# First attention of a two-layer perceiver: two preparations moved from VectorE and ScalarE to GpSimd, and the row maximum taken in two passes

## The diff under test

The padded queries (`a_qpad`, before on VectorE) and both parts of the value columns (`pair_hi` on ScalarE, `pair_lo` on VectorE) are computed by GpSimd, in a loop of its own. Padded queries are made as soon as the scores that used the old ones are done, one place ahead of the value columns in GpSimd's order. The maximum over 2048 columns was taken in passes of 1024, 512 and 512 columns, the second starting when bank 2 was done; it is now taken in two passes of 1024 columns, the second starting when bank 3 is done and masked.

```diff
@@ -103,7 +103,7 @@
         junk = sb("junk", [P, BANK], F32, early)
         g_hi = sb("g_hi", [P, 2, DC, D + 2], F32R, early)
         g_lo = sb("g_lo", [P, 2, DC, D + 2], F32R, early)
-        part_max = sb("part_max", [P, 2, 3], F32, early)
+        part_max = sb("part_max", [P, 2, 2], F32, early)
         sum_all = sb("sum_all", [P, 2, 1], F32, early)
         kb_sq = sb("kb_sq", [P, 2], F32, early)
         kb_sq_all = sb("kb_sq_all", [P, 2], F32, early)
@@ -438,6 +438,41 @@
                 gp.tensor_scalar(ctx_t[:, b, MIXED, :], ctx_t[:, b, MIXED, :], m_rest[:, 0:1], None, ALU.mult
                                  ).then_inc(s.c_masked, 1)
 
+            def a_qpad(b, k, i):
+
+                if i:
+                    pool.wait_ge(s.scores_ready, 2 * (HEADS * b + 2 * i - 2 + k) + 2)
+                gp.tensor_scalar(qpad[:, k, :, :], h_split[:, k, :, b * P:(b + 1) * P].bitcast(F32),
+                                 quarter[:, i:i + 1], None, ALU.mult).then_inc(s.qpad_ready, 1)
+
+            def a_pair(b, i):
+
+                def halves(t):
+                    return t.rearrange("p t (k d) -> p t k d", k=2)
+
+                if b or i:
+                    pool.wait_ge(s.pv_done, HPC * b + i)
+                pair = ctx_t[:, b, :, :].rearrange("p t (k n) -> p t k n", k=2)[:, :, :, i * HD:(i + 1) * HD]
+                gp.tensor_copy(halves(c_pair[:, :, 0:2 * HD]), pair).then_inc(s.c_pair_hi, 1)
+                pool.wait_ge(s.c_pair_hi, HPC * b + i + 1)
+                gp.tensor_tensor(halves(c_pair[:, :, 2 * HD:4 * HD]), pair, halves(c_pair[:, :, 0:2 * HD]).bitcast(F32),
+                                 ALU.subtract).then_inc(s.c_pair_ready, 1)
+
+            pool.wait_ge(s.split_ready, 1)
+            for b in range(B):
+                if b:
+                    pool.wait_ge(s.scores_ready, 2 * HEADS * b)
+                for k in range(2):
+                    a_qpad(b, k, 0)
+                pool.wait_ge((s.ctx_in0, s.ctx_in1)[b], 80)
+                a_pair(b, 0)
+                a_qpad(b, 0, 1)
+                for i in range(1, HPC):
+                    a_qpad(b, 1, i)
+                    if i + 1 < HPC:
+                        a_qpad(b, 0, i + 1)
+                    a_pair(b, i)
+
             def split_lo(b):
                 for g in range(NG):
                     tiles = slice(4 * g, 4 * g + 4)
@@ -648,7 +683,7 @@
                     cols = slice(j * BANK, (j + 1) * BANK)
                     m = split_mm(ps[:, cols], qpad[:, k, 0, :], qpad[:, k, 1, :],
                                  kT_hi[b][:, k, cols], kT_lo[b][:, k, cols], start=True, stop=True)
-                    if j:
+                    if j % 2:
                         m.then_inc(s.scores_ready, 1)
 
                 def a_turn(u, step, first):
@@ -1185,14 +1220,6 @@
                         sc.activation(probs[:, cols], ps[:, cols], ACT.Exp, bias=neg_max[:, k, 0:1],
                                       accum_out=row_sum[:, k, half:half + 1]).then_inc(s.probs_ready, 1)
 
-                def pair_hi(i, first):
-
-                    if not first:
-                        act.wait_ge(s.pv_done, HPC * b + i)
-                    sc.activation(c_pair[:, :, 0:2 * HD].rearrange("p t (k d) -> p t k d", k=2),
-                                  ctx_t[:, b, :, :].rearrange("p t (k n) -> p t k n", k=2)[:, :, :, bass.ds(i * HD, HD)],
-                                  ACT.Copy).then_inc(s.c_pair_hi, 1)
-
                 def a_copy_pt(u, k, step):
                     act.wait_ge(s.pt_psum, NG * u + step + 1)
                     sc.activation(aT_p_hi[:, 4 * step:4 * step + 4, k, :],
@@ -1217,11 +1244,8 @@
                             copy_sums(i - 1)
                         if nxt:
                             a_exp(u + 1, 1 - k, (1,))
-                        if k == 0 and not first:
-                            pair_hi(i, False)
 
                 a_exp(HEADS * b, 0, range(2), first=b == 0)
-                pair_hi(0, b == 0)
                 a_body(0, first=True)
                 with act.Fori(1, HPC - 1) as i:
                     a_body(i)
@@ -1502,35 +1526,21 @@
                         v.scalar_tensor_tensor(k_ms[:, b, j:j + 1], z[:, D:D + 1], 2.0, k_ms[:, b, j:j + 1],
                                                ALU.mult, ALU.add).then_inc(s.z_read, 1)
 
-                def a_qpad(k, hh):
-
-
-                    v.tensor_scalar(qpad[:, k, :, :], h_split[:, k, :, b * P:(b + 1) * P].bitcast(F32),
-                                    quarter[:, bass.ds(hh, 1)], None, ALU.mult).then_inc(s.qpad_ready, 1)
-
                 def a_max(u, k, part):
 
-                    dve.wait_ge(s.scores_ready, 3 * u + part + 1)
-                    if part == 2:
+                    dve.wait_ge(s.scores_ready, 2 * u + part + 1)
+                    if part == 1:
 
                         v.memset(mark[:], 0.0)
                         v.copy_predicated(ps[:, MASK_AT:TXT], future[:].bitcast(U32), fill[:]).then_inc(s.masked, 1)
                         dve.wait_ge(s.masked, u + 1)
-                    cols = (slice(0, 2 * BANK), slice(2 * BANK, 3 * BANK), slice(3 * BANK, KEYS))[part]
+                    cols = slice(part * 2 * BANK, (part + 1) * 2 * BANK)
                     v.tensor_reduce(part_max[:, k, part:part + 1], ps[:, cols], X_AXIS, ALU.max
                                     ).then_inc(s.part_max, 1)
-                    if part == 2:
-                        dve.wait_ge(s.part_max, 3 * u + 3)
+                    if part == 1:
+                        dve.wait_ge(s.part_max, 2 * u + 2)
                         v.tensor_reduce(neg_max[:, k, 0:1], part_max[:, k, :], X_AXIS, ALU.max,
                                         negate=True).then_inc(s.max_ready, 1)
-
-                def pair_lo(i):
-
-                    dve.wait_ge(s.c_pair_hi, HPC * b + i + 1)
-                    v.tensor_tensor(c_pair[:, :, 2 * HD:4 * HD].rearrange("p t (k d) -> p t k d", k=2),
-                                    ctx_t[:, b, :, :].rearrange("p t (k n) -> p t k n", k=2)[:, :, :, bass.ds(i * HD, HD)],
-                                    c_pair[:, :, 0:2 * HD].rearrange("p t (k d) -> p t k d", k=2).bitcast(F32),
-                                    ALU.subtract).then_inc(s.c_pair_ready, 1)
 
                 def a_copy_pt(u, k, step):
                     dve.wait_ge(s.pt_hi, NG * u + step + 1)
@@ -1550,14 +1560,9 @@
                     for k in range(2):
                         u = HEADS * b + 2 * i + k
                         nxt = not (last and k == 1)
-                        if not last:
-                            a_qpad(k, i + 1)
                         if nxt:
                             a_max(u + 1, 1 - k, 1)
-                            a_max(u + 1, 1 - k, 2)
                         for step in range(NG):
-                            if k == 1 and not first and step == 2:
-                                pair_lo(i)
                             if k == 1 and not first and step == 3:
                                 dve.wait_ge(s.inv_ready, HPC * b + i)
                                 add_pair(i - 1)
...
-                for k in range(2):
-                    a_qpad(k, 0)
-                for part in range(3):
+                for part in range(2):
                     a_max(HEADS * b, 0, part)
                 key_norms()
...
-                pair_lo(0)
                 a_max(HEADS * b + 1, 1, 0)
                 a_body(0, first=True)
```

## The computation

```python
HEADS = 16
hd = D // HEADS                       # 256 // 16
qh = q.reshape(B, Sq, HEADS, hd).transpose(0, 2, 1, 3)
kh = k.reshape(B, Sk, HEADS, hd).transpose(0, 2, 1, 3)
vh = v.reshape(B, Sk, HEADS, hd).transpose(0, 2, 1, 3)
scores = jnp.einsum('bhqd,bhkd->bhqk', qh, kh) / math.sqrt(hd)
scores = jnp.where(causal[None, None], scores, MASKED_BIAS)
attn = jax.nn.softmax(scores, axis=-1)
out = jnp.einsum('bhqk,bhkd->bhqd', attn, vh)
...
x = x + _L0_xattn_ref(_layernorm(x, axis=-1), ctx_2048, ctx_2048)   # keys and values are the context itself
```

## Baseline

| | |
|---|---|
| median of three runs | 1069.48 us |
| profiled execution | 1069.24 us, span 1067.5 us |
| busy over the span: PE, DVE, ACT, Pool | 934.0, 604.8, 487.7, 319.4 us |
| busy in 290 to 310 us (first attention): PE, DVE, ACT, Pool | 17.07, 16.80, 11.92, 0.00 us of 20 |
| reciprocal of the row sums of the first pair of batch 0; of its eighth pair | 109.86 us; 221.51 us |
| Pool elsewhere: a multiply of 128x256 by a column; a subtraction of 128x1024 | 0.934 us; 2.378 us |
| VectorE: padded query 128x256; lo value columns 128x512 | 0.348 us; 0.681 us |
| ScalarE: hi value columns 128x512 | 0.628 us |

### One profiled run, no edit

The page is one execution under the profiler, slowest core; times in us unless marked ns, Lnnn a source line. Parts: engine busy times, 40 slices in busy tenths (PEclk is TensorE's granted clock), DMA queues, the critical chain, the costliest instruction groups (busy, mean ns, idle before and its releaser), DMA issues.

```text
span 1067.5 us, 17921 instructions
## 1 busy us (share of the span) xinstructions
PE 934.0 (87%) x6021; PEld 829.9 (78%) x6021; DVE 604.8 (57%) x1498; ACT 487.7 (46%) x841; POOL 319.4 (30%) x598
## 2 busy tenths in 40 slices
PE   4978988988898856677999999999999999999666
PEld 3967777777787644556999999999999999999545
DVE  4248787768878755344555445545455545445444
ACT  3433656543656611136545455445455445455142
POOL 0000000000000000038777677777777774000000
PEclk8999999979999986589999999999999999999887
DMA  4560000000000010031011110111110111000400
GB/s 147 188 206 1 1 0 0 0 1 2 0 0 0 1 72 8 0 153 55 28 46 33 45 34 22 45 44 33 44 34 22 45 44 32 25 5 15 138 1 10
DMA packets 35026, 42.12 MB, mean 39 GB/s; under 512 B 4496, under 2 KB 28848, under 8 KB 34096
## 3 DMA queue, kind: packets, MB, share of 16 engines
q1 hardware_dynamic: 30768, 32.77, 9.9%
q0 software_dynamic: 1920, 4.72, 1.4%
q10 hardware_dynamic: 2304, 4.20, 1.0%
HBM read 33.53 MB, written 8.14 MB: 39 GB/s over the span
## 4 chain that ended last, share of the span: by engine, by line
PE 49%; DVE 2%; DMA 1%; SPq 0%; ACT 0%; issue 0%; DVEq 0%
PE ps_output L529 6%; PE ps_output L530 6%; PE ps_output L531 6%; PE ps_scores L531 5%; PE ps_scores L530 5%; PE ps_scores L529 5%; PE ps_transposed L902 5%; PE ps_misc L834 2%; PE ps_misc L937 2%; PE ps_misc L927 1%; PE ps_misc L946 1%; DMA bias<-in_L_attn_bo_dram 1%; PE ps_transposed L841 0%; PE ps_scores L1057 0%; PE ps_transposed L1045 0%; PE ps_transposed L1035 0%
## 5 line engine op out<-in xcount | busy, mean ns | idle before, releaser
L529 PE MATMUL ps_output<-c_hi,pT_hi 128*128 128x256 f32 x512 | 151.8, 296 | 0.1
L530 PE MATMUL ps_output<-c_hi,pT_lo 128*128 128x256 f32 x512 | 144.5, 282 | 0.0
L531 PE MATMUL ps_output<-c_lo,pT_hi 128*128 128x256 f32 x512 | 144.2, 282 | 0.0
L1198 ACT ACTIVATE aT_p_hi<-ps_transposed 128x512 fp32r<-128x512 f32 x128 | 71.6, 596 | 119.3 <-PE ps_transposed L661 119.1
L529 PE MATMUL ps_scores<-kT_hi,f_hi 128*128 128x512 f32 (+1 forms) x320 | 116.3, 364 | 1.3 <-DVE scores L1722 1.1
L438 POOL TENSOR_SCALAR ctx_t<-ctx_t,m_rest 128x256 f32<-128x256 f32 x2 | 1.9, 934 | 376.3 <-DVE x_resid L1546 376.3
L531 PE MATMUL ps_scores<-kT_lo,f_hi 128*128 128x512 f32 (+1 forms) x320 | 112.3, 351 | 0.0
L530 PE MATMUL ps_scores<-kT_hi,f_lo 128*128 128x512 f32 (+1 forms) x320 | 112.2, 351 | 0.0
L1538 DVE TENSOR_TENSOR aT_p_lo<-ps_transposed,aT_p_hi 128x512 fp32r<-128x512 f32 x128 | 83.6, 686 | 29.1 <-ACT aT_p_hi L1198 29.0
L529 PEld LDWEIGHTS ps_output<-c_hi,pT_hi 128*128 128x128 f32 x512 | 96.8, 189 | 1.0 <-issue 0.3
L530 PEld LDWEIGHTS ps_output<-c_hi,pT_lo 128*128 128x128 f32 x512 | 96.3, 188 | 0.8
(11 more groups left out here) (334 smaller groups left out, 2245.3 us busy)
## 6 DMA issues: line engine op xcount, KB each, us to landing
scratch_kw<-kst ACTq DMA_DIRECT2D x16, 256.0 KB, 3.6
kwT<-scratch_kw SPq DMA_DIRECT2D x16, 256.0 KB, 2.8
ctx_t<-in_ctx_dram SPq DMA_DIRECT2D x2, 1664.0 KB
gw<-in_L_xattn_k_w_dram SPq DMA_DIRECT2D x8, 256.0 KB, 3.0
gw<-in_L_xattn_ki_w_dram SPq DMA_DIRECT2D x8, 256.0 KB, 4.3
qw<-in_L_xattn_q_w_dram SPq DMA_DIRECT2D x1, 2048.0 KB, 8.0
r_bc<-scratch_r SPq DMA_DIRECT2D x2, 1024.0 KB, 5.8
vw<-in_L_xattn_v_w_dram SPq DMA_DIRECT2D x16, 128.0 KB, 2.2
```

Source lines behind the costliest of these rows:

```text
L529: mm(o, l_hi, r_hi, start=start, stop=False, skip_group_check=not group)
L530: mm(o, l_lo, r_hi, start=False, stop=False, skip_group_check=not group)
L531: return mm(o, l_hi, r_lo, start=False, stop=stop, skip_group_check=not group)
L1198: sc.activation(aT_p_hi[:, 4 * step:4 * step + 4, k, :], tp[:, step % 2, :].rearrange("p (t n) -> p t n", n=P), ACT.Copy).then_inc(s.pt_hi, 1)
```

## On the chip

New time over old: 1.0118, so slower.

The changed kernel takes 1082.17 us (median of five runs, 1078.38 to 1084.94) against 1068.97 us for the kernel before (median of five, 1064.93 to 1072.14). The ratio is 1.0118 with a 95% interval of 1.0091 to 1.0145: about 13 us slower (9.7 to 15.5 us by the interval), outside the range that was given, 1069 to 1081.5 us.

What follows compares the result with a forecast made beforehand. The prediction took TensorE to set the pace in the first attention, with no engine full. Its terms, 8.5 - 1.0 + 0.6 - 1.0 = +7 us, gave 1076.5 us, range 1069 to 1081.5 us.

Steps and rivals of the forecast that it cites:

- The maximum comes 0.53 us later in every turn k=1, 8.5 us in all: First attention, turns k=1: last maximum pass takes 1.22 instead of 0.69 us, delaying lo parts; 16 x 0.53 = 8.5 us more.
- about nothing net: First pair of each batch, turn k=0: as exposed without value products, but more held by VectorE's own work; no net change.
- Hardly any of the work taken off VectorE and ScalarE was on the path: First attention, per pair: two padded queries of 0.35 us, one 0.68 us subtraction, 0.63 us of ScalarE, hardly any on path.
- Pool's work stays off the path, apart from 0.6 us at the first start: Pool's some 5 us per 16 us pair has inputs early enough; first batch waits about 0.6 us longer for Pool's 0.93 us.
- The second batch starts 1.0 us earlier: Start of the second batch: it no longer waits 1.00 us for its padded query.
- the missing lo subtraction ahead of the first pair: Batch starts: the lo subtraction ahead of the first pair is gone, saving up to 0.68 us twice, 1.0 us in the sum.
- If VectorE sets the pace, 1061 us: VectorE's work paces most turns; pairs lose 2 x (0.35 + 0.16) us, half counts; about 1061 us; over 0.5% faster: chance 0.11.

## Looking back

### Why the direction was right and the size wrong

Forecast were 1076.5 us, 7 us more than before, in a range from 1069 to 1081.5 us; measured were 13.2 us more, 1082.17 us. The step that failed is the clock: the forecast added up waits and left TensorE's clock as it was, and the longer wait also sent it to half more often.

**The main cause of the outcome.** The maximum in two passes of 1024 columns makes the kernel slower by itself: put alone into the kernel before, it took 1083.37 us against 1071.77 us (ratio 1.0112, 1.0060 to 1.0163), while the moves to GpSimd alone took 1068.55 us (0.9978, 0.9950 to 1.0005). The second pass can start only after the fourth bank of scores is finished and masked, and then lasts 1.22 us where the last pass of 512 columns lasted 0.69 us. VectorE makes the lo parts of the current head only after it. In the second turn of a pair TensorE has nothing else to do meanwhile, and its wait for the first lo part went from 1.08 to 1.61 us.

**"The maximum comes 0.53 us later in every turn k=1, 8.5 us in all": right, but for the count.** A pair at the full clock went from 16.03 to about 16.61 us, 0.58 us, of which 0.53 us is that wait. The remaining 0.05 us may come from the first turn of a pair, whose last four transposes are held up a little (1.13 instead of 1.04 us for the eight transposes). The forecast counted 16 waits, but the last turn of each batch has no next head and so no maximum in it; its gap stayed as it was (2.08 us before, 2.04 us after). With 14 waits the term is 14 x 0.53 = 7.4 us, or 14 x 0.58 = 8.1 us. With needless products put into the wait, so that TensorE does not stand still, the changed kernel took 1071.76 us and the kernel before 1064.01 us. The difference, 7.75 us, is this term with the small terms of the batch starts in it. In the first turn of the first batch, where the forecast expected about nothing net, TensorE's wait was 1.66 us before and 1.57 us after.

**What the sum lacked: the clock that the longer wait costs.** The prediction added 0.53 us per wait and took TensorE's clock as given. Of the measured 13.2 us only about 8 are the wait; the other 5 or so, 13.2 - 7.75, are more stretches at half the granted clock, most of them 3.4 us long, that come after it. In the trace before, one of the twelve pairs inside the loops was lengthened by 1.5 us through such a stretch; in the trace of the changed kernel four were, 3 x 1.5 = 4.5 us more. With the ends of the two batches TensorE was busy at half clock for 30.4 us of the first attention instead of 19.7 us, and half of the difference, 5.4 us, is the estimated loss. These are single traces. The mean granted clocks that all runs recorded give less: 134.1 us at half clock in the whole changed kernel against 127.9 us, half of which is 3 us. So this part is 3 to 5 us; with the wait's 8 us that fits the measured difference, whose interval is 9.7 to 15.5 us. In the kernel with the two passes alone four of the twelve pairs were again long. That the standing still is behind them was shown by giving TensorE twelve needless products of 256 columns in each of those waits, with VectorE's delay left as it was: pairs stayed at 16.6 us, none of the twelve had such a stretch, and the changed kernel went from 1082.17 to 1071.76 us (medians beside the kernel before at 1068.97 and 1071.77 us; ratios 1.0118 and 1.0010). Over three such pairs the granted clock was 1.00, with TensorE busy for 15.74 to 15.86 us of 16.6 us. The Trainium skill, "TensorE: Matmul & The Clock Gate", "Part 1: The HAM clock gate (the "warmup" mystery)", says that the gate passes all or half of the clock pulses according to how busy TensorE has been recently; these runs agree. The profile before had the sign of it: it showed one pair of 17.56 us among pairs of 16.03 us, and the prediction did not ask what made that pair longer. Why just these four pairs fell to half clock and others with the same wait did not, the runs do not settle.

**"Hardly any of the work taken off VectorE and ScalarE was on the path": right.** With the moves alone a pair took 16.03 us, as before, although VectorE had 1.4 us less to do in it. The padded query and the lo subtraction had filled time in which VectorE waited anyway.

**"Pool's work stays off the path, apart from 0.6 us at the first start": right.** From the end of the split query to the first product with it went 0.53 us before (75.51 to 76.04 us) and 1.19 us after (78.43 to 79.62 us). Inside the pairs GpSimd's slower instructions were never waited for. The lone subtraction of the value columns took 1.30 us there against 0.68 us on VectorE, and VectorE's own lo parts stayed at 0.686 us beside it, so a contention between the two did not show.

**"The second batch starts 1.0 us earlier": right, too small to be seen in the medians.** The wait of 1.00 us for a padded query is gone. What exactly the missing lo subtraction ahead of the first pair brought, forecast as up to 0.68 us per batch, was not separated. The kernel with the moves alone took 1068.55 us beside 1071.77 us for the kernel before, a difference inside the noise.

**"If VectorE sets the pace, 1061 us": did not happen.** Fewer instructions and less busy time on VectorE (581.7 us instead of 604.8 us) went with a slower kernel, since what counted was when its last pass could start. The forecast's own price of this other way also left out the lo subtraction of 0.68 us per pair; with it the way would have come out lower still.

### What to carry to other kernels

Count for a reduction over banks that another engine is still filling only what comes after the last bank: one large last pass is cheaper in busy time and dearer on the path than a small one. Where TensorE is in the loop, price a longer wait twice, once as itself and once by the stretches at half clock in the trace, which here added 3 to 5 us to about 8 us; compare the period of the loop's quiet rounds with its odd ones before trusting a mean. And a wait of TensorE that can't be removed can be filled with products that nobody reads, which made even the kernel before 0.66% faster.

### What the runs showed of the hardware that was not expected

TensorE's granted clock fell to half in four of twelve pairs of a loop where it is busy for 14.33 us of 16.6 us, with a longest wait of 1.61 us. Where that wait is 1.08 us of 16.03 us, it fell in one pair of twelve (kernel before) and in two (moves alone). The extra products brought the busy time to 15.74 us of 16.60 us, and the clock stayed at 1.00 in all pairs of that trace that lie inside the loops. A stretch at half clock of 3.4 us inside the loops cost its pair 1.5 us (18.12 against 16.61 us, and 17.56 against 16.03 us).

GpSimd took 0.98 us for a padded query for which VectorE took 0.35 us, 1.30 us for the lo subtraction against 0.68 us, but 0.61 us for the plain conversion of 128x512 values against ScalarE's 0.63 us.
